# Embedding transposes in eight batches a tile instead of four

## The chip, the cores and the metric
The kernel runs on one core of a Trainium2 chip. The metric is the device time of one launch in microseconds. Before the change the median of three runs is 579.28 us (577.82 to 580.3).

## The reference
A recommendation tower (DLRM) in fp32 for 2048 samples. Each sample has 26 ids into 26 tables of 64 columns and 256 dense values.

```python
x = layer_norm(dense_t @ Wd.T, gd, bd)                        # 128 values a sample
y = layer_norm(jnp.einsum('bnd,ed->bne', sparse_t, Ws), gs, bs)  # 26 x 128
y = layer_norm(jnp.einsum('bne,pn->bep', y, Wsi), gsi, bsi)      # 128 x 32
T = jnp.concatenate([x[:, None, :], jnp.swapaxes(y, 1, 2)], axis=1)
Z = jnp.einsum('bnd,bmd->bnm', T, T)                          # 33 x 33 a sample
out = layer_norm(Z[:, TRIL_I, TRIL_J] @ Wl.T, gl, bl)         # 512, of which 384 are kept
h = jnp.concatenate([out_384, dense_t], axis=1)
h = relu(relu(h @ W_top1 + b_top1) @ W_top2 + b_top2)
y = h @ W_top3
```

## The kernel before
The batch is cut into 16 tiles of 128 samples, and each tile into 8 chunks of 16 samples. The program of every engine is written out by hand as a sequence of steps. In step k of tile t, s = 8 t + k is the current chunk; the engines work in the same step on the first matmul of chunk s (y0), on the second of chunk s - 1 (y1) and on the pair products of chunk s - 2 (Z). All order is kept by counting semaphores, and every engine runs its own instructions strictly in the order written.

**GpSimd** only gathers. A tile has 26 indirect DMAs (L415), each fetching 128 rows of 64 values. Two of them fill one block of 128 x 128 values, so a tile has 13 blocks, in one of two buffers `emb[b]`. GpSimd waits once a tile, for the indices (`idx_ready`).

**TensorE**, in the order of `step` (L582): y0 of chunk s (L592, six matmuls; the embedding is held as a high and a low part, so each product is three matmuls), y1 of chunk s - 1 (L603, 8 matmuls), `before_z` (parts of the layer behind, of the dense path and of the top MLP), then Z of chunk s - 2 (L528, 32 small matmuls), then `behind_z` (L564). Behind Z stand the transpositions of embedding blocks into the one PSUM bank `p_emb` (`embed_transposes`, L423, instruction L429) and further parts of the top MLP (L499, L507). A batch of blocks may be transposed once VectorE has finished with the batch before it (`emb_lo_ready`) and its rows have landed (`rows_in`).

**ScalarE**, in each step (L786): the copy of a batch from `p_emb` to `emb_hi` (`embed_copy`, L697) where the step has one, then the square root sd1 for chunk s - 2 (L795), the squares of y0 (L807) and their root (L811), the squares of y1 (L817), the copy of Z (L773), then parts of the tower behind.

**VectorE**, in each step: reciprocal r1 (L1049) and nbuf (L1051), on which Z waits; then the remainder of the batch, `emb_lo` = `p_emb` - `emb_hi` (`embed_rest`, L930), where the step has one; then r0 (L1063), y0s (L1066), the sum v1 (L1072) and parts of the tower behind, among them zn (L923), zs_lo (L1096, which subtracts 128 x 512 values from SBUF at the end of step 5) and the indices (L935).

The 13 blocks of a tile go in four batches, `BATCHES = [(0, 4), (4, 7), (7, 10), (10, 13)]`. Batch 0 is transposed in step 6 of the tile before, batches 1 to 3 in steps 0, 2 and 4; the copy and the remainder follow in the step after, and the y0 that needs them in the step after that. Chunk k reads the columns 208 k to 208 (k + 1) of `emb_hi` and `emb_lo`.

Of the kernel before, what the change touches and what calls it, by code (L numbers as in the profile page):

```python
# [38 lines left out]
DK = D_DENSE // P  # L39
BATCHES = [(0, 4), (4, 7), (7, 10), (10, 13)]  # L40
LAST_PAIR = TILES // 2 - 1
# [46 lines left out]
def dlrm_tower(nc, rows, ids, row_offsets, dense, ws, mix, bs_row, gs_rows, wd, wl_pairs, wl_x, pick_p, pick_q, ident,  # L88
               cols, w1, w2, y):
    where, n_cols = columns()  # L90
    with ExitStack() as ctx:
# [330 lines left out]
        def _(pe):  # L422
            def embed_transposes(t, b, q):  # L423

                lo, hi = BATCHES[q]
                pe.wait_ge(emb_lo_ready, at_least(t * 4 + q))
                for i in range(lo, hi):
                    pe.wait_ge(rows_in[b][i], at_least((t - b) * 16 + 32))
                    last = nc.tensor.transpose(p_emb[:, (i - lo) * P:(i - lo + 1) * P],  # L429
                                               emb[b][:, i, :, :].rearrange("p h d -> p (h d)"), ident_sb[:])  # L430
                last.then_inc(emb_tp, 1)
# [59 lines left out]
            x_sum(0, 0)  # L491
            embed_transposes(0, 0, 0)
            pe.wait_ge(mix_sum_in, 16)
            pe.wait_ge(bias_in, 32)
# [69 lines left out]
            def behind_z(it, b, k):  # L564

                t = tile_no(it, b)
                if k % 2 == 0 and k < 6 and exists(t):
                    embed_transposes(t, b, k // 2 + 1)
                if k == 6 and exists(t + 1):
                    embed_transposes(t + 1, 1 - b, 0)  # L570
                if k in TOP1_STEPS and exists(t - 2):
                    last = top1_matmul(TOP1_STEPS[k][1])
                    if k == 5:
                        last.then_inc(top1_mm, 1)
                if k == 5 and is_last(t - 1):
                    last_dense()
                if k == 7 and exists(t - 2):
                    top2_matmul(t - 2, 0)
                if k == 0 and exists(t - 3) and exists(t):
                    top2_matmul(t - 3, 1)  # L580

            def step(it, b, k):  # L582
# [3 lines left out]
                if is_chunk(s):  # L586
                    pe.wait_ge(emb_lo_ready, at_least(t * 4 + k // 2 + 1))
                    pe.wait_ge(y0s_ready, at_least(s - 1))
# [103 lines left out]
        def _(act):  # L692
            def embed_copy(t, q):
                lo, hi = BATCHES[q]
                act.wait_ge(emb_tp, at_least(t * 4 + q + 1))
                act.wait_ge(y0_ready, at_least((t - 1) * CHUNKS + 2 * q + 3))
                nc.scalar.copy(emb_hi[:, lo * P:hi * P], p_emb[:, 0:(hi - lo) * P]).then_inc(emb_hi_ready, 1)  # L697
# [88 lines left out]
            def step(it, b, k):  # L786
                t = tile_no(it, b)
                s = t * CHUNKS + k
                if k % 2 == 1 and k < 7 and exists(t):
                    embed_copy(t, (k + 1) // 2)  # L790
                if k == 7 and exists(t + 1):
# [100 lines left out]
        def _(dve):  # L892
# [33 lines left out]
            def embed_rest(t, q):  # L926

                lo, hi = BATCHES[q]
                dve.wait_ge(emb_hi_ready, at_least(t * 4 + q + 1))
                nc.vector.tensor_tensor(emb_lo[:, lo * P:hi * P], p_emb[:, 0:(hi - lo) * P],  # L930
                                        emb_hi[:, lo * P:hi * P].bitcast(F32), ALU.subtract).then_inc(emb_lo_ready, 1)
# [104 lines left out]
            def step(it, b, k):  # L1036
# [18 lines left out]

                if k % 2 == 1 and k < 7 and exists(t):
                    embed_rest(t, (k + 1) // 2)
                if k == 7 and exists(t + 1):
# [39 lines left out]
                if k == 6 and exists(t + 2):  # L1098
                    dve.wait_ge(ids_in[b], at_least((it + 2) * 16))
                    dve.wait_ge(emb_tp, at_least(t * 4 + 4))  # L1100
                    indices(b)
# [116 lines left out]
```

## Time and profile before

| | |
|---|---|
| median of three runs | 579.28 us (577.82 to 580.3) |
| the profiled execution | 578.65 us, its span 576.8 us |
| TensorE matmuls, weight loads busy | 518.8 us (90%), 448.4 us (78%) |
| VectorE, ScalarE busy | 420.4 us (73%), 436.8 us (76%) |
| GpSimd busy | 397.3 us (69%) |
| mean granted TensorE clock | 0.988 |

The span runs from the first to the last instruction; the run's time includes what lies around it. Busy shares are averages over the span. An engine's idle time is credited to what ended it; "issue" means that nothing the profile shows was waited for. The chain that ended last is followed back from the last instruction through what released each one.

### The profile page before, as it was taken

Reading aid. Unit: us, or ns where it says so; the run is one execution under the profiler, and the core shown is the slowest. Engines: PE = TensorE matmul, PEld = TensorE weight load, DVE = VectorE, ACT = ScalarE, POOL = GpSimd, SP = SyncE. Lnnn points to the kernel's source line nnn. Section 1 sums busy time; section 2 is a strip of 40 time slices with the busy share of each in tenths; the row PEclk is TensorE's granted clock in tenths of the full one; section 3 lists DMA queues with packets and bytes.
Section 4 is the critical chain, followed back from the end, with each engine's and each line's share of the span. In section 5 each row is a group of like instructions: output and inputs, shape, how many; then the busy total and the mean of one; then the engine's idle time right before and its main releaser. Section 6 shows DMA issues by size and latency. Waiting matters only on the chain.

```text
span 576.8 us, 19485 instructions
## 1 busy us (share of the span) xinstructions
PE 518.8 (90%) x7470; PEld 448.4 (78%) x7470; DVE 420.4 (73%) x1103; ACT 436.8 (76%) x1878; POOL 397.3 (69%) x420
## 2 busy tenths in 40 slices
PE   1678888999999999999999999999999999998987
PEld 0465767888788788888878798888888788888775
DVE  4596778677687878777786868777786868777812
ACT  1495878778788888788788888878788878878621
POOL 5777777777777777777777777777777777774000
PEclk9998899999999999999999999999999999999988
DMA  6411424324242423314242423314242332314030
GB/s 213 126 28 29 74 63 67 70 38 80 46 86 51 77 59 58 79 30 88 49 85 51 74 64 54 83 27 91 47 86 51 66 72 46 79 28 83 11 62 1
DMA packets 97462, 37.13 MB, mean 64 GB/s; under 512 B 81520, under 2 KB 88249, under 8 KB 97114
## 3 DMA queue, kind: packets, MB, share of 16 engines
q1 hardware_dynamic: 81724, 21.83, 17.5%
q0 software_dynamic: 13312, 13.66, 13.3%
q8 instruction: 60, 0.98, 0.7%
q10 hardware_dynamic: 2335, 0.41, 0.4%
q14 instruction: 31, 0.25, 0.2%
HBM read 26.93 MB, written 8.92 MB: 62 GB/s over the span
## 4 chain that ended last, share of the span: by engine, by line
POOL 66%; issue 21%; PE 8%; DMA 2%; ACT 1%; DVE 1%; ACTq 1%; SPq 0%; DVEq 0%
POOL emb L415 66%; PE p_y L603 1%; PE p_out L468 1%; DMA z_pairs<-zt 1%; PE p_mlp L507 1%; PE p_y L661 1%; PE p_y L592 1%; PE p_mlp L499 1%; PE p_z L528 1%; PE p_out L646 1%; DMA emb<-in_rows,idx_sb 0%; DMA offs_sb<-in_row_offsets 0%; DVE nbuf L1051 0%; ACTq L320 0%; PE p_emb L429 0%
## 5 line engine op out<-in xcount | busy, mean ns | idle before, releaser
L415 POOL DMA_INDIRECT emb<-in_rows,idx_sb x416 | 397.1, 955 | 130.1 <-issue 126.5
L807 ACT ACTIVATE y0sq<-p_y 104x128 f32<-104x128 f32 x512 | 134.7, 286 | 13.2 <-PE p_y L592 11.7
L603 PE MATMUL p_y<-mix_sb,y0s 105*128 105x128 f32 x1024 | 138.8, 279 | 1.0 <-DVE y0s L1066 0.9
L603 PEld LDWEIGHTS p_y<-mix_sb,y0s 105*128 105x128 f32 x1024 | 126.7, 193 | 5.2 <-DVE y0s L1066 5.0
L807 ACT ACTIVATION_READ_ACCUMULATOR y0sq<-p_y 104x1 f32 x512 | 111.7, 219 | 0.0
L1051 DVE SCALAR_TENSOR_TENSOR nbuf<-p_y,gs_out,r_sb 128x512 f32<-128x512 f32 x128 | 96.2, 751 | 4.5
L1066 DVE TENSOR_TENSOR y0s<-p_y,r_sb 104x512 f32<-104x512 f32 x128 | 88.5, 691 | 4.6 <-DVE r_sb L1063 0.3
L528 PEld LDWEIGHTS p_z<-nbuf 128*32 128x32 f32 x4096 | 44.6, 110 | 57.3 <-DVE nbuf L1051 40.1
L499 PE MATMUL p_mlp<-top_in,w_sb 128*128 128x128 f32 x600 | 86.8, 286 | 2.4 <-ACT y_rows L764 2.4
L1049 DVE RECIPROCAL r_sb<-sd_sb 128x16 f32<-128x16 f32 x128 | 32.0, 250 | 78.0 <-ACT sd_sb L795 76.6
L1072 DVE TENSOR_REDUCE v_sb<-y1sq 128x16 f32<-128x512 f32 x128 | 86.4, 675 | 0.9 <-ACT y1sq L817 0.9
L817 ACT ACTIVATE y1sq<-p_y,gs_out 128x512 f32<-128x512 f32 x128 | 85.6, 669 | 1.3 <-PE p_y L603 1.3
L773 ACT COPY zt<-p_z 128x136 f32<-128x136 f32 x128 | 50.9, 398 | 44.3 <-PE p_z L528 37.8
L592 PE MATMUL p_y<-ws_hi,emb_hi 128*104 128x256 f32 x256 | 82.9, 324 | 1.7 <-DVE emb_lo L930 1.6
L499 PEld LDWEIGHTS p_mlp<-top_in,w_sb 128*128 128x128 f32 x600 | 75.0, 195 | 6.8 <-issue 2.9
L528 PE MATMUL p_z<-nbuf 128*32 128x34 f32 x4096 | 59.0, 198 | 23.5 <-DVE nbuf L1051 22.7
L592 PE MATMUL p_y<-ws_hi,emb_lo 128*104 128x256 f32 x256 | 72.5, 283 | 0.0
L592 PE MATMUL p_y<-ws_lo,emb_hi 128*104 128x256 f32 x256 | 72.5, 283 | 0.0
L795 ACT ACTIVATE sd_sb<-v_sb,eps_sb 128x16 f32<-128x16 f32 x128 | 40.9, 319 | 21.2 <-DVE v_sb L1072 19.8
L592 PEld LDWEIGHTS p_y<-ws_hi,emb_hi 128*104 128x104 f32 x256 | 43.9, 171 | 4.2 <-issue 1.9
L429 PE MATMUL p_emb<-ident_sb,emb 128*128 128x128 f32 x208 | 39.6, 297 | 7.3 <-DMA emb<-in_rows,idx_sb 6.8
L1063 DVE RECIPROCAL r_sb<-sd_sb 104x4 f32<-104x4 f32 x128 | 22.5, 176 | 32.2 <-ACT sd_sb L811 29.7
(138 smaller groups left out, 717.6 us busy)
## 6 DMA issues: line engine op xcount, KB each, us to landing
z_pairs<-zt SPq DMA_DIRECT2D x62, 136.0 KB, 4.1
emb<-in_rows,idx_sb POOLq DMA_INDIRECT x416, 2.5
dense_x<-in_dense SPq DMA_DIRECT2D x16, 128.0 KB, 2.6
zs<-z_pairs SPq DMA_DIRECT2D x16, 128.0 KB
top_in<-in_dense SPq DMA_DIRECT2D x15, 128.0 KB
zs<-z_pairs SPq DMA_DIRECT2D x47, 32.0 KB
wl_raw<-in_wl_pairs SPq DMA_DIRECT2D x1, 1280.0 KB, 6.5
w_sb<-in_w SPq DMA_DIRECT2D x1, 1280.0 KB, 9.4
```

The source lines that it names most:

```text
L415: nc.gpsimd.indirect_dma_start(emb[b][:, i, h, :], None, rows, bass.IndirectOffsetOnAxis(ap=idx[:, b, blk:blk + 1], axis=0),).then_inc(row ...
L499: last = nc.tensor.matmul(p_mlp[:, mo * P:(mo + 1) * P], w1_sb[:, kc, mo * P:(mo + 1) * P], top_in[:, kc, :], start=kc == 0, stop=kc == ZK ...
L528: last = nc.tensor.matmul(p_z[32 * j:32 * j + 32, g * ZCOLS:(g + 1) * ZCOLS], nbuf[m][:, slot, 0:PROJ], nbuf[m][:, slot, :], start=True, s ...
L592: last = nc.tensor.matmul(p_y0[k % 2][0:ROWS, g2 * 256:(g2 + 1) * 256], x[:, ROWS * g:ROWS * (g + 1)], w[:].rearrange("p h e -> p (h e)"), ...
L603: last = nc.tensor.matmul(p_y1[m][:, g * P:(g + 1) * P], y0s[m][:, g, :], mix_sb[:].rearrange("r j p -> r (j p)"), start=True, stop=True)
L773: nc.scalar.copy(zt[bz][:, :, GPC * kz:GPC * (kz + 1)].rearrange("p q g -> p g q"), p_z[:, 0:GPC * ZCOLS].rearrange("p (g q) -> p g q", g= ...
L795: nc.scalar.activation(sd1[:], v1[:], ACT.Sqrt, bias=eps[:], scale=1.0 / PROJ).then_inc(sd1_ready, 1)
L807: last = nc.scalar.activation(y0sq[:, m, g, :], p_y0[m][0:ROWS, g * E:(g + 1) * E], ACT.Square, accum_out=ss[:, m, g:g + 1])
L817: nc.scalar.activation(y1sq[:].rearrange("e s p -> e (s p)"), p_y1[m][:], ACT.Square, scale=gs_out[:]).then_inc(sq_ready, 1)
L1051: nc.vector.scalar_tensor_tensor(nbuf[m][:, :, 0:PROJ], p_y1[m][:].rearrange("e (s p) -> e s p", p=PROJ), gs_out[:], r1[:].unsqueeze(2).to ...
L1066: nc.vector.tensor_tensor(y0s[m][0:ROWS], p_y0[m][0:ROWS].rearrange("r (g e) -> r g e", e=E), r0[:, m, :].unsqueeze(2).to_broadcast([ROWS, ...
L1072: nc.vector.reduce_sum(v1[:], y1sq[:], axis=AX_X).then_inc(v1_ready, 1)
```

## The change
The thirteen blocks of a tile are handled in eight batches of one or two blocks instead of four of three or four. Batch q holds what chunk q needs beyond the chunks before it. It is transposed behind Z two steps ahead of its y0: batches 2 to 7 in steps 0 to 5 of the tile, batches 0 and 1 of the next tile in steps 6 and 7. Copy (ScalarE) and remainder (VectorE) stand in the step between, first thing on ScalarE and behind nbuf on VectorE. Ahead of the loop the first tile's batches 0 and 1 are transposed. All semaphore counts go from four a tile to eight, and y0 of chunk s waits for its own batch.

```diff
@@ -37,7 +37,7 @@
 CONST_ROW = 64
 ZK = DIMS_IN_USE // P
 DK = D_DENSE // P
-BATCHES = [(0, 4), (4, 7), (7, 10), (10, 13)]
+BATCHES = [(0, 2), (2, 4), (4, 5), (5, 7), (7, 9), (9, 10), (10, 12), (12, 13)]
 LAST_PAIR = TILES // 2 - 1
@@ -423,7 +423,7 @@
             def embed_transposes(t, b, q):
                 lo, hi = BATCHES[q]
-                pe.wait_ge(emb_lo_ready, at_least(t * 4 + q))
+                pe.wait_ge(emb_lo_ready, at_least(t * CHUNKS + q))
                 for i in range(lo, hi):
                     pe.wait_ge(rows_in[b][i], at_least((t - b) * 16 + 32))
                     last = nc.tensor.transpose(p_emb[:, (i - lo) * P:(i - lo + 1) * P],
@@ -490,6 +490,7 @@
             x_transpose(0)
             x_sum(0, 0)
             embed_transposes(0, 0, 0)
+            embed_transposes(0, 0, 1)
             pe.wait_ge(mix_sum_in, 16)
             pe.wait_ge(bias_in, 32)
             pe.wait_ge(ws_lo_ready, 1)
@@ -564,10 +565,10 @@
             def behind_z(it, b, k):
                 t = tile_no(it, b)
-                if k % 2 == 0 and k < 6 and exists(t):
-                    embed_transposes(t, b, k // 2 + 1)
-                if k == 6 and exists(t + 1):
-                    embed_transposes(t + 1, 1 - b, 0)
+                if k < 6 and exists(t):
+                    embed_transposes(t, b, k + 2)
+                if k >= 6 and exists(t + 1):
+                    embed_transposes(t + 1, 1 - b, k - 6)
                 if k in TOP1_STEPS and exists(t - 2):
                     last = top1_matmul(TOP1_STEPS[k][1])
                     if k == 5:
@@ -584,7 +585,7 @@
                 s = t * CHUNKS + k
                 if is_chunk(s):
-                    pe.wait_ge(emb_lo_ready, at_least(t * 4 + k // 2 + 1))
+                    pe.wait_ge(emb_lo_ready, at_least(s + 1))
                     pe.wait_ge(y0s_ready, at_least(s - 1))
                     for g2 in range(2):
                         g = 2 * k + g2
@@ -692,8 +693,8 @@
         def _(act):
             def embed_copy(t, q):
                 lo, hi = BATCHES[q]
-                act.wait_ge(emb_tp, at_least(t * 4 + q + 1))
-                act.wait_ge(y0_ready, at_least((t - 1) * CHUNKS + 2 * q + 3))
+                act.wait_ge(emb_tp, at_least(t * CHUNKS + q + 1))
+                act.wait_ge(y0_ready, at_least((t - 1) * CHUNKS + min(q + 2, CHUNKS)))
                 nc.scalar.copy(emb_hi[:, lo * P:hi * P], p_emb[:, 0:(hi - lo) * P]).then_inc(emb_hi_ready, 1)
             def x_root(t):
@@ -786,8 +787,8 @@
             def step(it, b, k):
                 t = tile_no(it, b)
                 s = t * CHUNKS + k
-                if k % 2 == 1 and k < 7 and exists(t):
-                    embed_copy(t, (k + 1) // 2)
+                if k < 7 and exists(t):
+                    embed_copy(t, k + 1)
                 if k == 7 and exists(t + 1):
                     embed_copy(t + 1, 0)
                 if is_chunk(s - 2):
@@ -926,7 +927,7 @@
             def embed_rest(t, q):
                 lo, hi = BATCHES[q]
-                dve.wait_ge(emb_hi_ready, at_least(t * 4 + q + 1))
+                dve.wait_ge(emb_hi_ready, at_least(t * CHUNKS + q + 1))
                 nc.vector.tensor_tensor(emb_lo[:, lo * P:hi * P], p_emb[:, 0:(hi - lo) * P],
                                         emb_hi[:, lo * P:hi * P].bitcast(F32), ALU.subtract).then_inc(emb_lo_ready, 1)
@@ -1053,8 +1054,8 @@
                                                    r1[:].unsqueeze(2).to_broadcast([P, SLOTS, PROJ]),
                                                    ALU.mult, ALU.mult).then_inc(n_ready, 1)
-                if k % 2 == 1 and k < 7 and exists(t):
-                    embed_rest(t, (k + 1) // 2)
+                if k < 7 and exists(t):
+                    embed_rest(t, k + 1)
                 if k == 7 and exists(t + 1):
                     embed_rest(t + 1, 0)
                 if is_chunk(s):
@@ -1097,7 +1098,7 @@
                                             zs_hi[:, lo:hi, :].bitcast(F32), ALU.subtract).then_inc(zs_lo_ready, 1)
                 if k == 6 and exists(t + 2):
                     dve.wait_ge(ids_in[b], at_least((it + 2) * 16))
-                    dve.wait_ge(emb_tp, at_least(t * 4 + 4))
+                    dve.wait_ge(emb_tp, at_least(t * CHUNKS + CHUNKS))
                     indices(b)
                 if isinstance(t, int) and t < 2:
                     prepare_weights(t, k)
```

## Rows read from the trace of the kernel before

**Rows 1.** The page, part 4: shares of the chain that ended last, by engine.
```profile
POOL 66%; issue 21%; PE 8%; DMA 2%; ACT 1%; DVE 1%; ACTq 1%; SPq 0%; DVEq 0%
```

**Rows 2.** The instructions of L415: durations in ns, and idle before them.
```profile
L415 POOL DMA_INDIRECT emb<-in_rows,idx_sb x416: 940/944/1526, 4.0 to 526.7; - x139
...
  DVE idx_sb L935: 3.6, 1
```

**Rows 3.** Timeline, end of tile 15: start, duration (us), engine, line, operation.
```profile
524.22 0.95 POOL L415 DMA_INDIRECT emb<-in_rows,idx_sb  x1 [0.30 <-issue]
...
526.72 0.94 POOL L415 DMA_INDIRECT emb<-in_rows,idx_sb  x1 [0.30 <-issue]
...
529.85 0.55 PE L429 MATMUL p_emb<-ident_sb,emb 128*128 128x128 f32 x3
...
531.26 0.36 PE L592 MATMUL p_y<-ws_hi,emb_hi 128*104 128x256 f32 x1
```

**Rows 4.** TensorE's waits: us in total, times, longest.
```profile
PE p_z L528 <- DVE nbuf L1051: 22.7, 38, 1.8
...
PE p_emb L429 <- DMA emb<-in_rows,idx_sb: 6.8, 7, 1.8
```

**Rows 5.** Timeline of TensorE in tile 9, columns as in rows 3.
```profile
315.73 0.36 PE L592 MATMUL p_y<-ws_hi,emb_hi 128*104 128x256 f32 x1
...
318.20 0.46 PE L528 MATMUL p_z<-nbuf 128*32 128x34 f32 x32
318.59 0.55 PE L429 MATMUL p_emb<-ident_sb,emb 128*128 128x128 f32 x3
...
322.39 0.46 PE L528 MATMUL p_z<-nbuf 128*32 128x34 f32 x32 [0.24 <-DVE nbuf L1051]
...
325.17 0.55 PE L548 MATMUL p_mlp<-ident_sb,zn_sb 128*128 128x128 f32 x3 [0.22 <-DVE zn_sb L923]
...
326.59 0.55 PE L429 MATMUL p_emb<-ident_sb,emb 128*128 128x128 f32 x3
...
330.03 0.46 PE L528 MATMUL p_z<-nbuf 128*32 128x34 f32 x32 [0.84 <-DVE nbuf L1051]
...
334.28 0.55 PE L429 MATMUL p_emb<-ident_sb,emb 128*128 128x128 f32 x3
...
343.28 0.66 PE L429 MATMUL p_emb<-ident_sb,emb 128*128 128x128 f32 x4
...
347.25 1.16 PE L507 MATMUL p_mlp<-h_sb,w_sb 128*128 128x128 f32 x8
348.17 0.36 PE L592 MATMUL p_y<-ws_hi,emb_hi 128*104 128x256 f32 x1
```

**Rows 6.** The chain that ended last, landing of its last gather: start, us, what.
```profile
504.24 2.47 DMA emb<-in_rows,idx_sb
```

**Rows 7.** Timeline of ScalarE and VectorE in tile 9 and step 1 of tile 10.
```profile
344.85 0.61 ACT L697 CAST emb_hi<-p_emb 128x512 fp32r<-128x512 f32 x1
345.31 0.35 ACT L795 ACTIVATE sd_sb<-v_sb,eps_sb 128x16 f32<-128x16 f32 x1
...
353.02 0.48 ACT L697 CAST emb_hi<-p_emb 128x384 fp32r<-128x384 f32 x1
...
345.99 0.75 DVE L1051 SCALAR_TENSOR_TENSOR nbuf<-p_y,gs_out,r_sb 128x512 f32<-128x512 f32 x1
346.66 0.68 DVE L930 TENSOR_TENSOR emb_lo<-p_emb,emb_hi 128x512 fp32r<-128x512 f32 x1
```

**Rows 8.** Timeline, zs_lo beside a gather, in tile 9 and in tile 14.
```profile
339.21 0.94 POOL L415 DMA_INDIRECT emb<-in_rows,idx_sb  x1 [0.30 <-issue]
339.66 0.68 DVE L1096 TENSOR_TENSOR zs_lo<-zs,zs_hi 128x512 fp32r<-128x512 f32 x1
...
502.42 0.68 DVE L1096 TENSOR_TENSOR zs_lo<-zs,zs_hi 128x512 fp32r<-128x512 f32 x1
502.43 1.51 POOL L415 DMA_INDIRECT emb<-in_rows,idx_sb  x1 [0.31 <-issue]
```

## The prediction

> **What bounds the kernel now.** I read the chain that ended last first. It is two thirds GpSimd at L415, the gather of embedding rows, and 21% "issue", for this engine the 0.30 us between two gathers [rows 1]. The line's own view gives the pace: 416 gathers, the first at 4.0 and the last at 526.7 us, so (526.7 - 4.0) / 415 = 1.2595 us each and 26 x 1.2595 = 32.75 us a tile. Its one wait for another engine is 3.6 us, before the first gather [rows 2], and rows land 2.47 us after the start of their gather [rows 6]. So the last rows are there at 526.72 + 2.47 = 529.2 us, whatever the other engines do [rows 3, 6]. What can be had is the time from the last gather to the end, 576.8 - 526.7 = 50.1 us.
>
> Next, where TensorE meets the rows. Its waits name them for only 6.8 us, 7 times, against 22.7 us for nbuf [rows 4], which looks harmless. But tile 9 takes 348.17 - 315.73 = 32.44 us [rows 5] against 32.75 for its gathers: TensorE is just faster than its rows and leans on them. I find the place by a due date for each batch. Let the tile's first y0 matmul be zero, and let block 0 land at some time; block i lands 2.52 us x i later (two gathers a block). A batch whose last block i is transposed at offset d lets the tile start no earlier than 2.52 i - d after block 0's landing. With the rows of tile 9 [rows 5], and 0.11 us for each further block of a batch (0.66 us for four at 343.28, 0.55 for three at 334.28):
> - step 0, block 6: 15.12 - 3.08 = 12.0
> - step 2, block 9: 22.68 - 11.08 = 11.6
> - step 4, block 12: 30.24 - 18.77 = 11.5
> - step 6, block 3 of the next tile (the 16th): 40.32 - 27.88 = 12.4
>
> The last one binds, since it asks for four blocks at once. The chain shows the same: its last gather is that of 504.24, which is number 397, the second half of block 3 of tile 15. It lands 2.47 us later, at 506.71 [rows 6]; from there on the chain runs through TensorE's transposition of step 6 and its steps, and not through GpSimd.
>
> **The change, part by part.** *Smaller batches, due later.* Step k now transposes what step k + 2 reads; a tile keeps its 13 transpositions. The points behind Z are those of tile 9, shifted by 0.11 us for each block that comes earlier or later; in steps 1 and 3 the point is the Z row plus the 0.39 us for which a Z issues [rows 5]:
> - step 0, block 4: 10.08 - 2.86 = 7.2
> - step 1, block 6: 15.12 - 6.94 = 8.2
> - step 2, block 8: 20.16 - 10.97 = 9.2
> - step 3, block 9: 22.68 - 14.58 = 8.1
> - step 4, block 11: 27.72 - 18.66 = 9.1
> - step 7, block 3 of the next tile (the 16th): 40.32 - 31.41 = 8.9
>
> Steps 5 and 6 ask for a block less each time and for 7.3 and 7.7. The largest is now 9.2 instead of 12.4: a tile can start 3.2 us earlier against the gathers.
>
> The same directly at the end [rows 3]. Before, the third transposition of step 4 of tile 15 stood at 529.85 + 0.22 = 530.07, and step 5 began 1.19 us later, at 531.26. Now the last one of step 4 is block 11, complete two gathers before the end: 526.72 - 2.50 + 2.47 = 526.7. So step 5 begins at 527.9, 3.4 us earlier, and the transposition of block 12 in step 5 takes back 0.1. Block 8 lands at 519.2; with the 7.7 us that lie between the last transpositions of steps 2 and 4 in tile 9 it would put the latter at 526.9, but a stall there is absorbed by the 0.84 us that the Z of step 3 waits for nbuf anyway [rows 5]. Behind step 5 nothing changes but one copy and one rest: -3.3 us.
>
> *Can TensorE use it?* Only if its own tile stays under 32.75 us; it has 0.3 us a tile to catch up with now. In the odd steps the copy ahead of sd1 (L795) shrinks: it lasts 0.61 us for four blocks and 0.48 for three [rows 7], so 0.13 a block and 0.09 fixed. Step 1 goes from three blocks to one, 0.26 us less ahead of sd1, nbuf and Z, and Z waits 0.24 there; the 0.22 that TensorE waits for zn in step 2 hangs on the same chain of VectorE [rows 5]. I take -0.4 us a tile: 32.0 us. The four added copies are 4 x 0.09 = 0.36 us of ScalarE a tile; the four added rests, 0.68 us for four blocks [rows 7], at most 4 x 0.16 = 0.6 of VectorE, which both have idle. They come in steps 0, 2, 4 and 6, where sd1 now has 0.22 to 0.35 us of copy ahead of it. Z was not waiting in tile 9 in any of these [rows 5]. Taken: nothing; with the cover gone up to 4 x 0.35 = 1.4 us a tile.
>
> A page speaks against this part. The Trainium skill, "VectorE: DVE Perf Modes", section on the TRN2 errata, gives each ScalarE instruction from PSUM to SBUF a fixed 172 cycles at 1.2 GHz, 0.14 us, and advises against many small tiles. By it four more copies would be 0.57 us a tile instead of 0.36; added to the 32.0 in full that is still under 32.75.
>
> *Added waits.* In every step ScalarE now waits, ahead of sd1, for transpositions that TensorE has only just issued behind Z; behind that wait are queued sd1 and y0sq, and VectorE's r1, nbuf and so the next Z wait for them. From the last transposition that path is 0.35 of copy, then from sd1 to the end of nbuf 345.99 + 0.75 - 345.31 = 1.43 us [rows 7]: 1.8 in all. TensorE comes to its Z 318.20 - 315.73 = 2.47 us after the head of step 0 [rows 5], so the wait is covered. The transposition's own wait for emb_lo is covered as well: the rest starts 0.67 us after nbuf's start and lasts 0.68 - 2 x 0.13 = 0.42 for two blocks, so it ends 0.34 us after nbuf [rows 7], while Z issues for 0.39. In the first tile a second batch waits for the first one's rest ahead of y0; what moves there is lost again at the first wait for rows.
>
> *GpSimd itself.* One thing can move the floor. A gather that starts beside the zs_lo subtraction of L1096 grows: the one at 502.43 took 1.51 us instead of 0.94, with zs_lo from 502.42 for 0.68. Where zs_lo started 0.45 us into a gather (339.66 against 339.21) the gather kept its 0.94 [rows 8]. Undisturbed gathers stand 1.25 us apart (524.22, 526.72 and one between [rows 3]), so the long ones cost 415 x (1.2595 - 1.25) = 4 us over the run. The change moves zs_lo against the gathers, and this sum becomes anything from 0 to 14 x 0.57 = 8 us. I take it as unchanged and keep both ends, -4 and +4. That matches the Trainium skill, "SBUF — State Buffer", section "SBUF: two separate sides": a VectorE instruction with two SBUF inputs and GpSimd lock each other out of a shared port pair. By this rule the added rests, which read PSUM, would not disturb the gathers.
>
> **Sum.** The profiled run took 578.65 us (span 576.8); -3.3 gives 575.35. It lies 0.6 us under the median of three, 579.28; against that median I predict 576.0 us.
>
> **Rivals.**
> 1. *No change: the gain is given back.* zs_lo meets a gather's start in every tile, +4 against -3.3, 580 us; or TensorE's own tile stays at 32.7 and it never catches up, 579 us. For it: only 0.3 us of margin a tile now. Against: the 0.46 us of waits in steps 1 and 2 that have less in front of them.
> 2. *Slower: the added copy at the head of the even steps becomes the path to nbuf.* Place: L697 ahead of L795 in steps 0, 2, 4 and 6. Price: 1.4 less 0.4 is 1.0 us a tile, own tile 33.4, 15 x (33.4 - 32.75) = 9.8, less the 3.3: 585.8 us. It decides from an own tile of 32.75 + 3.3 / 15 = 32.97 us. For it: nbuf is already what TensorE waits for most [rows 4]. Against: 1.8 us of path under 2.5 us of TensorE's own work.
> 3. *Faster: the gathers escape zs_lo.* -3.3 - 4: 572.0 us.
>
> That the batches don't hold what a chunk reads can be excluded by counting: chunk k reads 208 (k + 1) columns, which is 2, 4, 5, 7, 9, 10, 12 and 13 blocks.
>
> **How the numbers follow.** Forecast 0.55, rival 1 0.22, rival 2 0.13, rival 3 0.10. The forecast alone, with half of the phase's ends, is 574 to 578. The range takes in all of rival 1 and 3 and the part of rival 2 next to its point of decision: 571.5 to 582. About 0.5% is what a measurement of this kernel can tell from no change, so the bounds are 576.4 and 582.2. The forecast lies at the first: 0.33 of its 0.55 counts as faster, with rival 3 that is 0.43; same 0.44; slower 0.13.
>
> **What the profile after would show.** Right: gathers still without a wait and the last near 526.7; step 5 of tile 15 beginning near 527.9; 46.8 us from the last gather to the end; waits for rows at L429 in steps 2, 4 and 7 and none for four blocks; 128 copies of ScalarE near 0.35 us. Wrong: if no wait for rows is left and that for nbuf has grown, rival 2 holds; if the last gather is issued clearly before or after 526.7, the port decided; if tiles of 32.4 us run with neither, TensorE had no margin.

## The result, and the profile after

| | before | after |
|---|---|---|
| median (18 runs each, side by side) | 578.93 us | 575.93 us |
| lowest to highest | 577.13 to 582.61 | 572.06 to 578.26 |
| ratio, 95% interval | | 0.9933 [0.9919, 0.9948] |
| the profiled execution, its span | 578.65, 576.8 us | 575.62, 573.8 us |

Faster by 3.0 us by the medians and by 3.9 us by the ratio (0.0067 x 578.93). Three groups of lines on the page after, the engines' busy times, the shares of the chain and the copy of a batch:

```profile
span 573.8 us, 19741 instructions
PE 516.4 (90%) x7470; PEld 450.3 (78%) x7470; DVE 427.6 (75%) x1167; ACT 442.7 (77%) x1942; POOL 396.7 (69%) x420
...
POOL 55%; issue 18%; PE 15%; DMA 5%; ACT 2%; DVE 2%; SPq 1%; ACTq 1%; DVEq 0%
...
L698 ACT CAST emb_hi<-p_emb 128x256 fp32r<-128x256 f32 (+1 forms) x128 | 43.9, 343 | 9.1 <-PE p_emb L429 8.4
```

There are 128 copies instead of 64, 343 ns each. The chain (followed back from the last instruction) leaves GpSimd earlier: 55% against two thirds [rows 1]. Gathers run as before; the view of their line:

```profile
L415 POOL DMA_INDIRECT emb<-in_rows,idx_sb x416: 940/944/1452, 4.1 to 526.1; - x139
```

The last one at 526.1 against 526.7 [rows 2]. TensorE's waits:

```profile
PE p_z L529 <- DVE nbuf L1052: 18.5, 23, 1.8
PE p_emb L429 <- DMA emb<-in_rows,idx_sb: 11.6, 10, 2.7
```

Those for nbuf fell from 22.7 to 18.5 us and those for rows rose from 6.8 to 11.6 [rows 4]. TensorE runs into its rows more often than before.

The best view of the lead is the distance from a tile's first gather (GpSimd's timeline) to its first y0 (TensorE's). In after, tile 12 and tile 15:

```profile
396.65 0.94 POOL L415 DMA_INDIRECT emb<-in_rows,idx_sb  x1 [0.30 <-issue]
409.38 0.36 PE L593 MATMUL p_y<-ws_hi,emb_hi 128*104 128x256 f32 x1
...
494.82 0.94 POOL L415 DMA_INDIRECT emb<-in_rows,idx_sb  x1 [0.30 <-issue]
510.43 0.36 PE L593 MATMUL p_y<-ws_hi,emb_hi 128*104 128x256 f32 x1
...
529.75 0.36 PE L593 MATMUL p_y<-ws_hi,emb_hi 128*104 128x256 f32 x1
```

and in before:

```profile
396.66 0.94 POOL L415 DMA_INDIRECT emb<-in_rows,idx_sb  x1 [0.30 <-issue]
413.28 0.36 PE L592 MATMUL p_y<-ws_hi,emb_hi 128*104 128x256 f32 x1
```

I call this the distance of a tile. Tile 12 starts 12.73 us behind its first gather, before it was 16.62. That is close to what the due dates give in full: block 0 is complete 1.25 + 2.47 = 3.72 us after the first gather, so the bounds are 3.72 + 12.4 = 16.1 before and 3.72 + 9.2 = 12.9 after. But tile 15 starts 15.61 us behind, against 16.36 before, and its step 5 begins at 529.75 (last row) instead of 531.26 [rows 3]: 1.5 us of the lead is left. Three things took the rest. The first is in tile 12 (SyncE's, GpSimd's and TensorE's timelines):

```profile
416.94 3.37 SPq L337 DMA_DIRECT2D z_pairs<-zt  x4
417.88 0.95 POOL L415 DMA_INDIRECT emb<-in_rows,idx_sb  x1 [0.30 <-issue]
...
422.88 0.33 PE L429 MATMUL p_emb<-ident_sb,emb 128*128 128x128 f32 x1 [2.73 <-DMA emb<-in_rows,idx_sb]
```

and the same gather in the chain:

```profile
417.88 4.96 DMA emb<-in_rows,idx_sb
```

The rows of block 8, which has the largest due date of all, landed after 4.96 us instead of 2.47 [rows 6]. Their gather began 0.94 us after the first of the four writes of Z products (z_pairs), and TensorE stood still for 2.73 us. It is the last gather in the chain.

The second is the granted clock behind that wait. The windows view of TensorE from this transposition to the head of the next tile, first for tile 11, where the same transposition waited 0.78 us, then for tile 12, then for the stretch in it that ran slowly (bounds, length, then busy time of TensorE, its weight loads, VectorE, ScalarE and GpSimd, the granted clock, share and GB/s of DMA):

```profile
388.72:409.38 20.66, 20.59 (x302) 18.45 (x303) 15.74 (x44) 17.39 (x77) 15.48 (x18) 1.00 0.33 68
422.88:444.82 21.94, 21.94 (x302) 19.81 (x303) 15.46 (x40) 16.98 (x75) 16.76 (x18) 0.92 0.24 55
424.35:427.75 3.40, 3.40 (x47) 3.11 (x46) 3.06 (x9) 2.32 (x11) 2.60 (x3) 0.51 0.37 92
```

The same 302 matmuls took 1.28 us longer, at 1.2 GHz for 3.4 us of them (granted 0.51) and at 2.4 GHz otherwise. Tile 12 took 35.44 us instead of some 32.0, and the distance of tile 13 is 15.71 us, 3.0 more than that of tile 12. The kernel before has no such stretch between tiles 2 and 14, the kernel after has three, in tiles 2, 3 and 12; those in tiles 3 and 12 begin 1.3 and 1.5 us after a wait for rows of 2.42 and 2.73 us.

The third is that nothing was caught up behind it: tiles 13 and 14 took 32.54 and 33.06 us instead of 32.0. There the chain leaves TensorE and goes through the round trip of Z through DRAM, its four writes (L337) and then the reads. In tile 14:

```profile
484.95 0.61 SPq L337
...
487.24 5.09 DMA z_pairs<-zt
...
494.36 4.04 DMA zs<-z_pairs
...
498.42 0.02 ACT zs_hi L785
```

This is 13.5 us from the first write to the use, and 13.0 in tile 13, and ScalarE waited for it in both; in tiles 4 to 11 it didn't wait. There TensorE had caught up from a distance of 15.55 us in tile 4, behind the same kind of late landing in tile 3, to the 12.73 of tile 12. What the wait holds up in step 5 of tile 14 (ScalarE's and TensorE's timelines):

```profile
498.42 0.62 ACT L785 CAST zs_hi<-zs 128x512 fp32r<-128x512 f32 x1 [1.30 <-DMA zs<-z_pairs]
498.95 0.37 ACT L698 CAST emb_hi<-p_emb 128x256 fp32r<-128x256 f32 x1
...
500.65 0.46 PE L529 MATMUL p_z<-nbuf 128*32 128x34 f32 x32 [1.14 <-DVE nbuf L1052]
```

ScalarE waits 1.30 us for Z to come back from DRAM, the copy of the next batch and sd1 stand behind that wait, and TensorE waits 1.14 us for nbuf.

The profiled executions are 3.0 us apart, though, not 1.5. The other half lies in the last matmuls of the top layers. The windows view and TensorE's timeline there, before:

```profile
567.00:572.50 5.50, 5.50 (x31) 5.22 (x32) 1.30 (x4) 1.62 (x4) 0.00 (x0) 0.69 0.00 0
...
567.48 4.57 PE L661 MATMUL p_y<-top_in,w_sb 128*128 128x128 f32 x24
```

and after:

```profile
565.70:569.50 3.80, 3.80 (x32) 3.57 (x32) 1.19 (x4) 1.51 (x4) 0.00 (x0) 1.00 0.01 2
...
566.07 2.94 PE L662 MATMUL p_y<-top_in,w_sb 128*128 128x128 f32 x24
```

The same 24 matmuls of L661 (L662 after) took 4.57 us before and 2.94 after, because the clock there was 0.69 in one and 1.00 in the other. That is 1.6 us. The change touches nothing there. A stretch at half the clock at this place isn't bound to the kernel before: the kernel after without zs_lo (below) has one at 562.6 us, and the kernel before with half the gathers has none. So I take it for chance of one execution.

How the medians share the clock can be seen in part. The mean granted clock of the 18 runs after has a median of 0.982; of the kernel before, the runs beside the experiments have medians of 0.988 to 0.991. The five fastest runs after (572.06 to 573.93 us) had 0.985 to 0.991, the five slowest (576.47 to 578.26 us) 0.973 to 0.976. Since a late landing costs time by itself and can be followed by a stretch at half the clock, these runs don't separate the two.

### The profile page after: what moved, and what is told of

It is laid out like the page before. It is cut to its first block, busy times and chain, and to the rows that moved or that the text cites. A ratio compares the mean times of both kernels' runs of the same rounds, so it can differ in the third digit from the quotient of the medians.

```text
span 573.8 us, 19741 instructions
## 1 busy us (share of the span) xinstructions
PE 516.4 (90%) x7470; PEld 450.3 (78%) x7470; DVE 427.6 (75%) x1167; ACT 442.7 (77%) x1942; POOL 396.7 (69%) x420
## 4 chain that ended last, share of the span: by engine, by line
POOL 55%; issue 18%; PE 15%; DMA 5%; ACT 2%; DVE 2%; SPq 1%; ACTq 1%; DVEq 0%
POOL emb L415 55%; DMA z_pairs<-zt 3%; PE p_y L604 3%; PE p_out L468 2%; PE p_y L593 2%; PE p_mlp L500 2%; PE p_z L529 2%; PE p_mlp L508 1%; DMA zs<-z_pairs 1%; PE p_emb L429 1%; DMA emb<-in_rows,idx_sb 1%; SPq L337 1%; PE p_out L647 1%; ACT y0sq L808 1%; DVE nbuf L1052 1%
## 5 line engine op out<-in xcount | busy, mean ns | idle before, releaser
L415 POOL DMA_INDIRECT emb<-in_rows,idx_sb x416 | 396.5, 953 | 130.1 <-issue 126.5
L604 PEld LDWEIGHTS p_y<-mix_sb,y0s 105*128 105x128 f32 x1024 | 128.6, 196 | 3.0 <-DVE y0s L1067 1.7
L500 PEld LDWEIGHTS p_mlp<-top_in,w_sb 128*128 128x128 f32 x600 | 79.0, 202 | 6.2 <-issue 3.4
L1050 DVE RECIPROCAL r_sb<-sd_sb 128x16 f32<-128x16 f32 x128 | 32.3, 252 | 63.4 <-ACT sd_sb L796 63.2
L529 PE MATMUL p_z<-nbuf 128*32 128x34 f32 x4096 | 59.4, 199 | 19.5 <-DVE nbuf L1052 18.5
L429 PE MATMUL p_emb<-ident_sb,emb 128*128 128x128 f32 x208 | 54.5, 316 | 13.3 <-DMA emb<-in_rows,idx_sb 11.6
L698 ACT CAST emb_hi<-p_emb 128x256 fp32r<-128x256 f32 (+1 forms) x128 | 43.9, 343 | 9.1 <-PE p_emb L429 8.4
L796 ACT ACTIVATE sd_sb<-v_sb,eps_sb 128x16 f32<-128x16 f32 x128 | 40.9, 320 | 12.4 <-DVE v_sb L1073 12.0
```

What stands on the lines that cost most here:

```text
L415: nc.gpsimd.indirect_dma_start(emb[b][:, i, h, :], None, rows, bass.IndirectOffsetOnAxis(ap=idx[:, b, blk:blk + 1], axis=0),).then_inc(row ...
L500: last = nc.tensor.matmul(p_mlp[:, mo * P:(mo + 1) * P], w1_sb[:, kc, mo * P:(mo + 1) * P], top_in[:, kc, :], start=kc == 0, stop=kc == ZK ...
L529: last = nc.tensor.matmul(p_z[32 * j:32 * j + 32, g * ZCOLS:(g + 1) * ZCOLS], nbuf[m][:, slot, 0:PROJ], nbuf[m][:, slot, :], start=True, s ...
L604: last = nc.tensor.matmul(p_y1[m][:, g * P:(g + 1) * P], y0s[m][:, g, :], mix_sb[:].rearrange("r j p -> r (j p)"), start=True, stop=True)
```

## The experiments

Every kernel ran beside runs of the kernel before; ratios are to that, with 95% intervals.

### Is it the distance to the rows? A longer row of gathers

Both kernels got a 27th gather a tile, so that rows bind hard (27 x 1.26 = 34 us a tile).

```diff
                 pool.wait_ge(idx_ready, t + 1)
+                nc.gpsimd.indirect_dma_start(spare[:, t, :], None, rows,
+                    bass.IndirectOffsetOnAxis(ap=idx[:, b, 0:1], axis=0)).then_inc(spare_in, 16)
```

> The kernel before with a 27th gather ahead of the 26 of every tile, into a buffer that nobody reads: GpSimd needs 34.0 us a tile instead of 32.75, far more than TensorE's own tile (32.1 to 32.4 us). The last gather moves by 16 x 1.25 = 20 us, to about 546.7. Both theories expect the same here: TensorE bound by rows in every tile, about 50 us from the last gather to the end, 599 us. It is the base for the next run.

> The changed kernel with the same 27th gather. Theory of due dates (smaller and later batches let a tile start 3.2 us earlier against the gathers): 3.3 us less than the kernel before with 27 gathers, 595.7 us, and waits for rows at the transpositions of most tiles. Rival, own pace (the change pays because TensorE's own tile is shorter, 32.0 instead of 32.3 us): with gathers of 34.0 us a tile a shorter own tile is worth nothing, so no difference, 599 us. Rival, chance of landings: no difference either.

Measured 597.61 us, 1.0318 [1.0280, 1.0357], and 593.84 us, 1.0272 [1.0238, 1.0305]: 3.8 us apart by the medians, though the intervals overlap. The distances in the traces are clearer. Tile 15 of the kernel before with 27:

```profile
512.93 0.95 POOL L414 DMA_INDIRECT spare_sb<-in_rows,idx_sb  x1 [0.30 <-issue]
530.13 0.36 PE L599 MATMUL p_y<-ws_hi,emb_hi 128*104 128x256 f32 x1
```

and of the kernel after with 27:

```profile
511.35 0.95 POOL L414 DMA_INDIRECT spare_sb<-in_rows,idx_sb  x1 [0.30 <-issue]
524.73 0.36 PE L600 MATMUL p_y<-ws_hi,emb_hi 128*104 128x256 f32 x1
```

17.2 against 13.4 us; over tiles 4 to 15 the mean is 17.7 against 14.2. From the last gather to the end it is 50.3 against 46.4. That is a lead of 3.5 us against the 3.2 of the due dates, whatever TensorE's own tile is, since here it has 1.6 us a tile or more to catch up with (34.0 less 32.4).

### What is TensorE's own tile? Half the gathers

From tile 2 on only one half of each block is fetched (the embeddings are therefore incomplete).

```diff
-                    for h in range(2):
+                    for h in range(2 if t < 2 else 1):
...
-                    pe.wait_ge(rows_in[b][i], at_least((t - b) * 16 + 32))
+                    pe.wait_ge(rows_in[b][i], at_least((t - b) * 8 + 32))
```

> The kernel before, from tile 2 on with only the first gather of each block (13 a tile; the second half of a block keeps the rows of an earlier tile), so GpSimd needs 16.2 us a tile and rows bind nowhere after tile 1. Both theories: TensorE's own tiles, 32.2 us. Start 21.2, tile 0 about 30, tile 15 starts near 504 and the end is some 65.5 us later: 570 us. Base for the next run.

> The changed kernel with the same half of the gathers. Due dates alone: they are worth nothing here, so only the 1.2 us of the earlier first chunk remain, 569 us. Own pace as I predicted it (0.3 to 0.4 us a tile less waiting in steps 1 and 2): 1.2 + 15 x 0.3 = 5.7 us less than its base, 564 us. If the added copies and rests cost TensorE time, it is slower than its base.

Measured 571.18 us, 0.9876 [0.9847, 0.9904], and 561.19 us, 0.9703 [0.9670, 0.9736]: 10.0 us apart where 5.7 were expected. One whole tile of either in TensorE's timeline, with all that it waits for another engine, and in the windows view. The kernel before with half the gathers:

```profile
310.25 0.36 PE L592 MATMUL p_y<-ws_hi,emb_hi 128*104 128x256 f32 x1
316.92 0.46 PE L528 MATMUL p_z<-nbuf 128*32 128x34 f32 x32 [0.24 <-DVE nbuf L1051]
...
319.70 0.55 PE L548 MATMUL p_mlp<-ident_sb,zn_sb 128*128 128x128 f32 x3 [0.22 <-DVE zn_sb L923]
...
324.55 0.46 PE L528 MATMUL p_z<-nbuf 128*32 128x34 f32 x32 [0.84 <-DVE nbuf L1051]
...
342.69 0.36 PE L592 MATMUL p_y<-ws_hi,emb_hi 128*104 128x256 f32 x1
```

```profile
310.25:342.69 32.44, 31.11 (x470) 27.40 (x468) 25.25 (x66) 27.01 (x117) 12.26 (x14) 1.00 0.24 51
```

The kernel after with half the gathers:

```profile
303.62 0.36 PE L593 MATMUL p_y<-ws_hi,emb_hi 128*104 128x256 f32 x1
...
312.64 0.55 PE L549 MATMUL p_mlp<-ident_sb,zn_sb 128*128 128x128 f32 x3 [0.22 <-DVE zn_sb L924]
...
317.23 0.46 PE L529 MATMUL p_z<-nbuf 128*32 128x34 f32 x32 [0.69 <-DVE nbuf L1052]
...
335.38 0.36 PE L593 MATMUL p_y<-ws_hi,emb_hi 128*104 128x256 f32 x1
```

```profile
303.62:335.38 31.76, 30.81 (x469) 27.25 (x468) 25.67 (x71) 27.36 (x121) 12.28 (x14) 1.00 0.25 53
```

Own tiles of 32.44 and 31.76 us. The waits fall from 0.24 + 0.22 + 0.84 = 1.30 to 0.22 + 0.69 = 0.91, by the 0.4 us that I had taken; but TensorE's busy time falls too, from 31.11 to 30.81, with the same matmuls (one fewer in the record). The medians over the tiles are 32.43 and 31.78. Tile 2 starts 2.8 us earlier (80.7 against 83.5), and tiles 2 to 14 together are 7.1 us shorter. In the complete kernel what lies beyond the pace of the gathers is lost. Rival 2 is out: the added copies at the head of the even steps don't make the tile longer.

### Is it the four blocks at once?

The kernel after, but with the first four blocks of a tile in one batch in step 6, as before:

```diff
-BATCHES = [(0, 2), (2, 4), (4, 5), (5, 7), (7, 9), (9, 10), (10, 12), (12, 13)]
+BATCHES = [(0, 4), (4, 5), (5, 7), (7, 9), (9, 10), (10, 12), (12, 13)]
...
-                if k >= 6 and exists(t + 1):
-                    embed_transposes(t + 1, 1 - b, k - 6)
+                if k == 6 and exists(t + 1):
+                    embed_transposes(t + 1, 1 - b, 0)
```

> The changed kernel but for one thing: the first four blocks of a tile are again one batch, transposed in step 6 of the tile before (seven batches a tile). Due dates: the batch of step 6 asks for block 3 again at 12.4, as in the kernel before, so the lead over the gathers is gone although all other batches stay small and late; what is left is TensorE's shorter own tile (31.8 against gathers of 32.6), 0 to 1 us: 577.5 to 578.5 us. Rival, own pace or lighter copies make the gain: it stays, about 575.5 us.

Measured 577.42 us, 0.9969 [0.9951, 0.9987], just clear of the kernel after. The mean distance of tiles 4 to 15 is 16.4 us, against 16.9 before and 14.5 after, and 16.1 by the due date. One due date of 12.4 takes most of the lead back, with all the other batches still small.

And the reverse, the kernel before with only that batch cut in two:

```diff
-BATCHES = [(0, 4), (4, 7), (7, 10), (10, 13)]
+BATCHES = [(0, 2), (2, 4), (4, 7), (7, 10), (10, 13)]
...
-                if k == 6 and exists(t + 1):
-                    embed_transposes(t + 1, 1 - b, 0)
+                if k >= 6 and exists(t + 1):
+                    embed_transposes(t + 1, 1 - b, k - 6)
```

> The kernel before but for one thing: its first batch of four blocks is split in two, transposed in steps 6 and 7 of the tile before, the rest in threes as before (five batches a tile). Due dates: step 6 drops from 12.4 to about 7.7, but block 6 in step 0 stays at 12.0 and now decides: 0.4 us less, 578 us. Rival, the four blocks at once were the fault: the whole gain, about 575.5 us.

Measured 577.98 us, 0.9993 [0.9972, 1.0015]: no gain. So neither part of the change brings the time alone. That the largest date counts is what the first of these two kernels shows. The second doesn't show it: its date of 12.0 would put the tiles 3.7 + 12.0 = 15.7 us behind their first gathers, but from tile 3 on they are 17.9 to 19.5 behind, and TensorE doesn't wait for rows once from there to the end. In this execution tile 2 took 37.43 us, with waits for rows of 1.78 and 2.33 us and 6.8 us at half the clock (0.50) behind them, and tiles 3 to 14, at 32.68 us in the mean against 32.66 of their gathers, never caught up with the rows again. What its 12.0 is worth stays open.

### What do the gathers lose to zs_lo?

In both kernels the zs_lo subtraction was cut to one column from tile 2 on (the low part of Z is then missing from the layer behind).

```diff
+                    w = P if t == 1 else 1
...
-                    nc.vector.tensor_tensor(zs_lo[:, lo:hi, :], zs[1 - b][:, lo:hi, :],
-                                            zs_hi[:, lo:hi, :].bitcast(F32), ALU.subtract).then_inc(zs_lo_ready, 1)
+                    nc.vector.tensor_tensor(zs_lo[:, lo:hi, 0:w], zs[1 - b][:, lo:hi, 0:w],
+                                            zs_hi[:, lo:hi, 0:w].bitcast(F32), ALU.subtract).then_inc(zs_lo_ready, 1)
```

> The kernel before with the zs_lo subtraction (two SBUF operands, 128 x 512) cut to one column of each block from tile 2 on, which leaves out the low part of one product. Port theory: no gather grows any more, the gathers end 3 to 4 us earlier, at 523; but TensorE's own tile of 32.4 us is then as long as that of its gathers (32.5), so only part of it arrives, 575 to 577 us. Rival (gathers grow by chance or by memory traffic): they end near 526.5 as before and the time stays at 578.

> The changed kernel with the same cut. Port theory: gathers end at 523 too, and TensorE with its own tile of 31.8 us follows them: 3 to 4 us less than the changed kernel, 572 us, a wider distance to its base than without the cut. Rival: no change, 575.5 us.

Measured 577.06 us, 0.9977 [0.9958, 0.9995], and 571.88 us, 0.9874 [0.9846, 0.9902]. The gathers' view, of the kernel before without it and then of the kernel after:

```profile
L415 POOL DMA_INDIRECT emb<-in_rows,idx_sb x416: 940/944/1394, 3.7 to 522.8; - x139
```

```profile
L415 POOL DMA_INDIRECT emb<-in_rows,idx_sb x416: 940/944/1321, 4.0 to 523.6; - x139
```

The last gather starts at 522.8 and 523.6 instead of 526.7 and 526.1. So the subtraction does cost the gathers 2.5 to 4 us. The kernel before can hardly use this: with a pace of 1.2509 us a gather, or 32.52 a tile, its own tile of 32.43 leaves no room. In fact its tiles 8 to 14 took 32.5 to 33.2 us, and its distance grows from 17 to 20.6 us. The kernel after, with an own tile of 31.78, takes it in full: its distance is 13.4 us in the mean, and it is 4.1 us faster by the medians. The own tile thus matters after all, as soon as the gathers get faster.

Can it be had in a complete kernel? I cut the large subtraction into four of 128 columns, each of 0.28 us, two in step 5 and two in step 6, where the small one already stands:

```diff
+LO_STEPS = {5: (0, 1), 6: (2, 3, 4)}
...
+                    for cc in LO_STEPS[k]:
+                        dve.wait_ge(zs_hi_ready, at_least(2 * (t - 1) + cc // QB + 1))
+                        nc.vector.tensor_tensor(zs_lo[:, cc, :], zs[1 - b][:, cc, :],
+                                                zs_hi[:, cc, :].bitcast(F32), ALU.subtract).then_inc(zs_lo_ready, 1)
```

> The changed kernel, complete, with the zs_lo subtraction of 128 x 512 in four of 128 x 128 (0.28 us each), two at the end of step 5 and two in step 6. Port theory: a gather is held from its start to the end of the subtraction, so its growth falls about with the square of the subtraction's length; the growth of 3 to 4 us over the run falls to about 1, at 0.3 us a tile more of VectorE, which is hidden: 2 us less than the changed kernel, 574 us. Rival: the number of port conflicts counts, not their length: 576 to 577 us.

Measured 578.08 us, 0.9975 [0.9952, 0.9999]; the expectation missed, and this kernel is slower than the kernel after (0.9933 [0.9919, 0.9948]). The gathers' view, and VectorE's and GpSimd's timelines at the two places of one tile where a gather began beside a subtraction:

```profile
L416 POOL DMA_INDIRECT emb<-in_rows,idx_sb x416: 940/944/1594, 3.8 to 528.7; - x139
```

```profile
338.40 0.48 DVE L1099 TENSOR_TENSOR zs_lo<-zs,zs_hi 128x128 fp32r<-128x128 f32 x2
338.66 1.14 POOL L416 DMA_INDIRECT emb<-in_rows,idx_sb  x1 [0.30 <-issue]
...
342.42 0.68 DVE L1099 TENSOR_TENSOR zs_lo<-zs,zs_hi 128x128 fp32r<-128x128 f32 x3
342.60 1.51 POOL L416 DMA_INDIRECT emb<-in_rows,idx_sb  x1 [0.30 <-issue]
```

The pieces stand back to back, two in step 5 (0.48 us) and three in step 6 (0.68 us), where the kernel after has 0.68 and 0.28. They hold a gather up as one long subtraction does: the gather of 342.60 took its 0.94 us and the 0.5 us that the subtractions still lasted. The growth over the 1.25 us spacing, (528.7 - 3.8) - 415 x 1.25 = 6.1 us, is twice the (526.1 - 4.1) - 518.75 = 3.2 us of the kernel after.

Why it is so much can be estimated. If a gather starts at any moment of its 1.25 us alike, subtractions of length L in a row cost L x L / 2.5 us: 0.22 us a tile for 0.68 and 0.28, 0.28 for 0.48 and 0.68, or 3.0 and 3.9 us over 14 tiles. By this estimate no gain was to be had from these two rows of pieces, which I had reckoned as single ones. The rest, up to 6.1, is where the starts happened to fall: with subtractions like those of the kernel before or after, the growth in the traces of this document goes from 1.3 us (the kernel after with 27 gathers) to 4.1 (that with the first four blocks in one batch).

### Do the writes of Z make rows late?

The kernel after, with the four z_pairs writes cut to one of 34 columns from tile 2 on (Z is then incomplete):

```diff
+            if small:
+                return queue.dma_start(scratch[b][0:PROJ, 0:1, 32 * j:32 * j + 32], zt[b][32 * j:32 * j + 32, 0:1, :])
             return queue.dma_start(scratch[b][0:PROJ, :, 32 * j:32 * j + 32], zt[b][32 * j:32 * j + 32, :, :])
...
-                        pair_write(sp, 1 - b, j).then_inc(z_out[1 - b], 16)
+                        pair_write(sp, 1 - b, j, t > 2).then_inc(z_out[1 - b], 16)
```

> The changed kernel with the four z_pairs writes of a tile cut to one of 34 columns from tile 2 on (the pair products are then old ones): most of the small packets are gone. Theory of late landings: gathers beside the z_pairs writes land 3 to 5 us after their start instead of 2.5, and at blocks 8 to 12 that is where the due dates now lie; without the writes every gather lands in 2.5 us and the time falls by 1 to 2 us, to 574.5 us. Rival: landings don't matter, TensorE follows the pace of the gathers anyway: 576 us.

Measured 573.74 us, 0.9892 [0.9864, 0.9920], just touching the interval of the kernel after. The mean distance of tiles 4 to 15 is 13.2 us, against 14.5; the last gather starts at 526.6, so the gain doesn't come from there. I take a block as landed with the last update of its semaphore. In the kernel after, eight gathers of a block's second half began 0.8 to 1.2 us after the first of the four writes of their tile: two of them, both of block 8, landed 4.8 and 5.0 us after their start (tiles 3 and 12), the other six after 3.2 to 3.7. With the small writes there are nine that began 0.7 to 1.0 us after the first write, from tile 3 on, and they landed after 2.3 to 2.9. Of all 208 blocks 46 landed later than 3 us, against 63; of blocks 8 and 9, which lie beside the writes, 7 against 18. This bears the mechanism out: rows are late beside those writes, and about 2 us (575.93 - 573.74) go that way.

The writes aren't the only cause of late rows, though. The jump in tile 3 is gone, that in tile 12 is not (TensorE's timeline):

```profile
422.08 0.33 PE L431 MATMUL p_emb<-ident_sb,emb 128*128 128x128 f32 x1 [1.90 <-DMA emb<-in_rows,idx_sb]
```

Block 8 landed after 3.8 us there, a stretch of 3.4 us at half the clock followed, and the distance went from 12.46 to 14.58 us. What delayed these rows stays open.

### Two places for the transpositions

The kernel after with the transpositions at the end of what stands behind Z, behind the matmuls of the top layers:

```diff
             def behind_z(it, b, k):
-                if k < 6 and exists(t):
-                    embed_transposes(t, b, k + 2)
-                if k >= 6 and exists(t + 1):
-                    embed_transposes(t + 1, 1 - b, k - 6)
...
                     top2_matmul(t - 3, 1)
+                if k < 6 and exists(t):
+                    embed_transposes(t, b, k + 2)
+                if k >= 6 and exists(t + 1):
+                    embed_transposes(t + 1, 1 - b, k - 6)
```

> The changed kernel with the transpositions behind the top-MLP parts of behind_z (steps 0, 3, 4, 5, 7) instead of right behind Z. Due dates: block 8 of step 2 stays at 9.2 and decides, so nothing is gained there; the path from the transposition over the copy, sd1 and nbuf to the next Z (1.8 us) is no longer covered by 0.9 us of top-MLP matmuls. Theory: the wait for transpositions at the head of ScalarE's step is then on the path in steps 1, 4, 5 and 6, own tile 0.3 to 1 us longer: 578 to 585 us. Rival (ScalarE has enough slack, a later due date helps): 575 us.

Measured 573.85 us, 0.9895 [0.9864, 0.9926]. The expectation missed: the cover that the copies lose was not needed, and tiles without a wait for rows still take 31.8 us. It has the best median of the complete kernels, but its interval overlaps that of the kernel after. A transposition that comes later can take later rows, so I tried it with 27 gathers (the kernel after with 27: 1.0272):

> The changed kernel with the transpositions last in behind_z and with the 27th gather of a tile, so that rows bind in every tile; its base is the changed kernel with 27 gathers, 593.8 us. If only the largest due date counts (step 2, block 8, 9.2, which the new place does not move), the time is that of the base, 594 us. If the second largest ones count too, because gathers land late now and then (steps 4 and 7 go from 9.1 and 8.9 to 8.0), it is 1 to 2 us less, 592 to 593 us, and waits for rows are left in step 2 alone.

Measured 595.51 us, 1.0287 [1.0259, 1.0315]. No gain where due dates bind hardest, so later dates are not what its 2 us come from, if they are real. That stays open.

## Why the prediction was right, and where not

*The bound: right.* Rows set the pace, and TensorE leans on them through one date a tile. Absolute distances of 16.1 and 12.9 us follow from the due dates, 16.6 and 12.7 were seen in tile 12. From tile 1 on the waits for rows were mostly those of step 2 (5 of 9, 8.2 of 10.4 us), where the largest date lies; step 7 had one, of 0.38 us. From tile 4 to tile 10 there was none, as TensorE was still catching up.

*Due dates, -3.3 us: mechanism right, size about right.* With 27 gathers the lead is 3.5 us of distance and 3.8 of time; in the complete kernel 3.0 by the medians. That the largest date decides is shown by the kernel with four blocks in one batch; the one with batches of three only shows that its time doesn't fall. That the median of 575.93 us lies so near the forecast of 576.0 is luck in part: in the profiled execution 1.9 us were lost up to step 5 of tile 15 that the forecast didn't have, and 1.6 us were won by the clock at the end that it didn't have either.

*Step 5 of tile 15 at 527.9: missed, it was 529.75.* The step that failed is the one that took each landing as 2.47 us. The batch with the largest date now waits for block 8, and that is gathered beside the writes of z_pairs in some tiles: it landed after 4.8 us or more in tiles 3 and 12. I had asked of the moved waits only what they have in front of them, not what else uses the DMA engines at that moment. The nbuf wait of 0.84 us did absorb its part, as forecast: there was none in tile 12. But two terms were in no list of mine. One is the clock: behind that wait 3.4 us ran at 1.2 GHz, 1.28 us more for the same matmuls. The other is the wait for Z to return from DRAM, 1.39 us of ScalarE in tile 13 and 1.30 in tile 14. A late landing could be caught up at 0.45 to 0.75 us a tile (32.75 less tiles of 32.0 to 32.3), but these two tiles took 32.54 and 33.06. This wait isn't due to the lead: Z's first write stands 7.6 us behind the head of tiles 3 to 15, and with half the gathers, where TensorE never waits for rows in these tiles, seven of them had such a wait too, of up to 1.67 us. From the last gather to the end it was 47.7 us instead of 46.8, and it would have been 49.3 at the clock that the tail had before.

*Own tile, -0.4 us: mis-sized.* It was -0.65. The term was a sum of waits, and the waits did fall by 0.4, but partly by luck: the 0.24 us of step 1 went, the 0.22 for zn stayed, and 0.15 came off the nbuf wait of step 3, which I had not counted. What the term left out is 0.3 us of TensorE's busy time. Where that comes from, with the transpositions spread over all steps, the runs don't tell. It cost the forecast little: where TensorE meets its rows, its own tile only sets how fast it catches up again.

*Added copies, rests and waits at nothing: right.* Own tiles are shorter, not longer. A copy of two blocks took 0.380 us and one of one block 0.282, so 0.098 a block and 0.18 fixed. Each copy by its own row, a tile has 128 x 0.343 / 16 = 2.74 us of them against 33.0 / 16 = 2.06 before (L697: 64 in 33.0 us), 0.68 more. ScalarE's busy time rose by only (442.7 - 436.8) / 16 = 0.37 a tile, close to the 0.36 forecast, since neighbours overlap in part. The Trainium skill's rule ("VectorE: DVE Perf Modes", TRN2 errata), 0.57, lies between the two, and all three were covered.

*GpSimd unchanged: right in sum* (3.9 us of growth before, 3.2 after), with both ends shown to be real: 0.3 and 0.8 us without zs_lo, 6.1 us with it in pieces. The rule from "SBUF — State Buffer" of the Trainium skill held in one direction: a gather that starts while the subtraction of two SBUF operands runs is held up, and doubling the number of rests, which read PSUM, didn't add to it. The other direction isn't seen: the subtraction that started 0.45 us into a gather took its 0.68 us all the same [rows 8].

*Rivals.* 1 did not come about (the interval excludes no change), but late landings, the clock behind them and the wait for Z took half of the lead in the profiled execution. 2 fell with the own tile. 3 is what happens when zs_lo is gone, 571.9 us against the 572.0 of its price, but the change doesn't bring it.

## What to carry to other kernels

Where a steady stream feeds a consumer that is only just faster, give every batch a due date (its last element's number times the pace, less the point at which it is taken) and cut the largest; as long as it stands, cutting the others gives little, as the batch of four left in place showed here. Then look at what else moves data when the batch with the largest date arrives. A landing late by 2.5 us counts there, less the waits that it makes needless, and TensorE's clock can fall behind such a wait, which here cost 1.3 us more. All this is only caught up at the rate by which the consumer is faster, if no other wait takes that rate away.

## What was unexpected of the hardware

- Indirect gathers that began 0.8 to 1.2 us after the first of four writes with short packets landed after 3.2 to 5.0 us instead of 2.5; with these writes cut to one of 34 columns, after 2.3 to 2.9.
- A gather is held up until the subtraction of two SBUF operands beside it ends, whether that is one instruction or several back to back. In pieces of 0.28 us, two and three in a row, the run lost 6.1 us instead of 3.2.
- Behind a wait for rows of 2.73 us the granted clock was 0.51 for 3.4 us, and the same 302 matmuls took 21.94 us instead of 20.66.
- The same 24 matmuls at the end of the kernel took 4.57 or 2.94 us, at a granted clock of 0.69 or 1.00, with nothing changed there.
